# Context keys of the first cross attention moved ahead of the first self attention's stacks, and split part by part

## The diff under test

The planner puts the transposes of the normalized context (`ctx_turn`) and the keys of unit 1 (`ctx_keys`) ahead of all other steps as soon as the query of the second half of unit 0 is emitted; the second group of biases and `add_bias` come after the split of the keys. The split works on two column ranges of up to 802 instead of four of 401, first both pieces of part 1, then both of part 2, and the stores of part 1 wait for part 1 alone. Four early steps get unused matmuls ahead of them (4096 columns ahead of the first transpose of unit 0). Costs of the planner for the split and for the load change, so later steps can be ordered otherwise too.

```diff
--- before.py
+++ after.py
@@ -103,13 +103,13 @@
     "max": (0.15, ("DVE", 0.51)), "self_max": (0.21, ("DVE", 0.66)), "negated": (None, ("DVE", 0.66)),
     "neg": (0.1, ("ACT", 1.2)), "scores": (0.36, ("ACT", 1.03)), "values": (0.57,), "take": (None, ("ACT", 0.4)),
     "spread": (1.0, ("DVE", 0.58)), "o_turn": (0.2, ("ACT", 0.3)), "project": (0.25,), "mlp_out": (1.1,),
-    "hidden": (1.0, ("ACT", 1.5)), "ctx_split": (None, ("POOL", 3.0)), "ctx_ratio": (None, ("POOL", 8.0)),
+    "hidden": (1.0, ("ACT", 1.5)), "ctx_split": (None, ("POOL", 2.5)), "ctx_ratio": (None, ("POOL", 8.0)),
     "gates": (0.5, ("DVE", 1.0)), "biases": (1.0, ("DVE", 0.9)), "add_bias": (None, ("POOL", 5.0)), "gelu_set": (None, ("ACT", 1.28)), "exp_set": (None, ("ACT", 1.28)),
 }
 COST_OF_PART = {"ctx_values": 3 * ((1.03, ("ACT", 0.6)),) + ((0.3, ("ACT", 0.27)),),
                 "ctx_turn": 3 * ((0.56, ("ACT", 0.6)),) + ((0.15, ("ACT", 0.27)),),
                 "ctx_keys": 3 * ((0.87, ("ACT", 1.2)),) + ((0.15, ("ACT", 0.5)),)}
-DRAIN, HOP, LOAD = 0.12, 0.06, 17.0
+DRAIN, HOP, LOAD = 0.12, 0.06, 12.5
 TABLE = 1.28
 AT_ONCE = 0.08
 NEEDED_AHEAD = 4
@@ -182,7 +182,7 @@
     busy = {"PE": 0.0, "DVE": 5.5, "ACT": 0.0, "POOL": 8.0}
     end = {("turned", 1, s): 5.0 + 0.4 * s for s in range(HALVES)}
     end.update({("ctx_turn", "raw", c): 0.0 for c in range(TURNS_OF_CTX)})
-    end["ctx_normed",] = 8.0
+    end["ctx_normed",] = 0.0
     released = {"ring": [0.0] * 3, "st": [0.0] * 2}
 
     def norm_of(step):
@@ -319,9 +319,8 @@
     turns = [(u, s, n) for u in range(UNITS) for s in range(HALVES) for n in range(TURNS[u])]
     scored, summed, negs = [], [], []
     chains = [to_unit(0, s) for s in range(HALVES)]
-    biases_ = [("biases", 1), ("add_bias",)]
-    biases_ += [("ctx_turn", "L1", c) for c in range(TURNS_OF_CTX)] + [("ctx_keys", 1, c) for c in range(TURNS_OF_CTX)]
-    biases_ += [("ctx_split", 1, c) for c in range(CHUNKS)]
+    biases_ = [("ctx_turn", "L1", c) for c in range(TURNS_OF_CTX)] + [("ctx_keys", 1, c) for c in range(TURNS_OF_CTX)]
+    biases_ += [("ctx_split", 1, c) for c in range(CHUNKS)] + [("biases", 1), ("add_bias",)]
     last = (HALVES - 1, BATCHES - 1)
 
     extras = [(("ctx_values", 1, c), ("add_bias",), (1, 0, 0)) for c in range(TURNS_OF_CTX)]
@@ -365,8 +364,8 @@
                 if step[0] in ("spread", "o_turn", "project") and any(c[0] in ("spread", "o_turn", "project") for c in earlier):
                     continue
                 consider(0, step, k)
-        if biases_ and ("self_keys", 0, HALVES - 1) in end:
-            consider(0.5, biases_[0], "biases")
+        if biases_ and ("query", 0, 1) in end:
+            consider(-1 if biases_[0][0] in ("ctx_turn", "ctx_keys") else 0.5, biases_[0], "biases")
         if negs:
             consider(1, negs[0], "neg")
         if len(summed) < len(scored):
@@ -430,7 +429,7 @@
     return steps
 
 
-WARM = {}
+WARM = {("gates",): 1024, ("turn", 1, 0): 4096, ("turn", 1, 1): 512, ("self_keys", 0, 0): 1024}
 STEPS = plan()
 
 
@@ -802,8 +801,8 @@
 
                 turn_is_read(sp, last_of("ctx_keys", u))
                 store(u, 0)
-                sp.wait_ge(k_parts_ready, CHUNKS * (n + 1))
                 for part in (1, 2):
+                    sp.wait_ge(k_parts_ready, CHUNKS * n + 2 * part)
                     store(u, part)
                 if u == 1:
 
@@ -892,11 +891,15 @@
             def ctx_split(step):
 
                 _, u, c = step
-                at = slice(c * MXW, min((c + 1) * MXW, NC))
+                part, n = divmod(c, 2)
+                at = slice(n * 2 * MXW, min((n + 1) * 2 * MXW, NC))
                 turn_is_read(pool, last_of("ctx_keys", u))
-                link(pool.tensor_tensor(kf[:, at], kf[:, at], k_parts[:, 0, at], ALU.subtract))
-                link(pool.tensor_copy(k_parts[:, 1, at], kf[:, at]))
-                pool.tensor_tensor(k_parts[:, 2, at], kf[:, at], k_parts[:, 1, at], ALU.subtract).then_inc(k_parts_ready, 1)
+                if part == 0:
+                    link(pool.tensor_tensor(kf[:, at], kf[:, at], k_parts[:, 0, at], ALU.subtract))
+                    pool.tensor_copy(k_parts[:, 1, at], kf[:, at]).then_inc(k_parts_ready, 1)
+                    pool.wait_ge(k_parts_ready, CHUNKS * (STACK_RANK[u] - 1) + c + 1)
+                else:
+                    pool.tensor_tensor(k_parts[:, 2, at], kf[:, at], k_parts[:, 1, at], ALU.subtract).then_inc(k_parts_ready, 1)
 
             parts_of = {"start": start, "mask": mask, "ctx_root": ctx_root, "add_bias": add_bias,
                         "ctx_ratio": ctx_ratio_, "ctx_split": ctx_split}
```

## The program it belongs to

```python
# second block: x is (8, 256, 128), context is (8, 1601, 128), 16 heads of 8
q, k, v = split(modulate(_ln(x), shift_a, scale_a) @ W_qkv + b_qkv)
x = x + gate_a[:, None] * (attention(q, k, v) @ W_proj + b_proj)   # self unit 0
q_c = _ln(x) @ W_qc + b_qc
k_c, v_c = split(_ln(context) @ W_kvc + b_kvc)                      # does not depend on x
x = x + attention(q_c, k_c, v_c) @ W_cproj + b_cproj                # cross unit 1
x = x + gate_m[:, None] * mlp(modulate(_ln(x), shift_m, scale_m))
```

## The kernel as it stood

| | before |
|---|---|
| median of 3 runs | 493.79 us (491.44 to 495.13) |
| the profiled execution | 496.57 us |
| its span on the slowest core (core 3) | 494.7 us |
| spans of the eight cores | 480.3 to 494.7 us |
| PE busy | 439.6 us (89%) |
| VectorE (DVE) busy | 313.6 us (63%) |
| ScalarE (ACT) busy | 292.9 us (59%) |
| GpSimd (POOL) busy | 70.0 us (14%) |
| chain that ended last | PE 63%, DVE 14%, ACT 10%, DMA 6%, issue 4% |

### Profiler output for the unedited kernel

How to read it: one execution, slowest core, us unless ns; L and a number is a source line. 1 busy time by engine, 2 the same in 40 slices (tenths; PEclk the granted TensorE clock), 3 DMA queues, 4 the chain that set the end, 5 groups by cost and what they waited for, 6 DMA issues and landing times.

```text
span 494.7 us, 14232 instructions; the slowest of 8 cores (480.3 to 494.7 us)
## 1 busy us (share of the span) xinstructions
PE 439.6 (89%) x5729; PEld 263.9 (53%) x5729; DVE 313.6 (63%) x836; ACT 292.9 (59%) x419; POOL 70.0 (14%) x87
## 2 busy tenths in 40 slices
PE   1899989789999999888996989999997999899977
PEld 0487767456225556555653562365654565555654
DVE  2462542745768997720348487799876887689800
ACT  2323244865207877768667650387785778567694
POOL 4900802520780000000007000000000000000000
PEclk9989758999659999999999895799999999989999
DMA  8984000448457000000004670000000000000000
GB/s 219 320 292 97 5 1 1 100 103 263 104 121 246 2 3 3 1 3 3 2 2 99 131 238 0 2 3 3 3 2 3 1 3 3 1 3 3 7 3 8
DMA packets 9154, 29.76 MB, mean 60 GB/s; under 512 B 1010, under 2 KB 2035, under 8 KB 8580
## 3 DMA queue, kind: packets, MB, share of 16 engines
q1 hardware_dynamic: 8372, 27.18, 19.4%
q10 hardware_dynamic: 720, 1.67, 1.3%
HBM read 21.29 MB, written 9.20 MB: 62 GB/s over the span
## 4 chain that ended last, share of the span: by engine, by line
PE 63%; DVE 14%; ACT 10%; DMA 6%; issue 4%; POOL 2%; SPq 1%; ACTq 0%; POOLq 0%
PE banks L1264 15%; PE banks L1216 12%; PE st L933 6%; PE st L1243 6%; ACT probs L1496 6%; PE banks L1328 5%; DVE chunk_max L1736 4%; DMA k_stack<-stack_image 2%; DMA k_stack<-in_weights_first 2%; PE banks L1276 2%; PE banks L933 2%; DMA stack_image<-k_parts 1%; PE banks L1080 1%; DVE chunk_max L1742 1%; ACT q_stack L1489 1%
## 5 line engine op out<-in xcount | busy, mean ns | idle before, releaser
L1736 DVE TENSOR_REDUCE chunk_max<-banks 128x1 f32<-128x401 f32 (+1 forms) x384 | 198.3, 568 | 39.4 <-PE banks L1216 34.9
L1496 ACT ACTIVATE probs<-st 128x1024 f32<-128x1024 f32 x172 | 172.4, 1024 | 39.5 <-PE st L1243 36.1
L1264 PE MATMUL banks<-probs,v_ones 128*16 128x128 f32 (+1 forms) x2752 | 109.5, 278 | 8.9 <-ACT probs L1496 7.2
L1216 PE MATMUL banks<-k_stack,q_stack 64*128 64x401 bf16 (+1 forms) x384 | 107.3, 357 | 10.5 <-DVE chunk_max L1736 6.3
L1264 PEld LDWEIGHTS banks<-probs,v_ones 128*16 128x16 f32 (+1 forms) x2752 | 61.0, 96 | 34.2 <-ACT probs L1496 18.7
L1243 PE MATMUL st<-q_stack,k_stack 64*128 64x128 bf16 (+1 forms) x1248 | 66.2, 218 | 0.2 <-ACT q_stack L1489 0.2
L1216 PEld LDWEIGHTS banks<-k_stack,q_stack 64*128 64x128 bf16 x384 | 30.3, 94 | 65.0 <-issue 55.6
L1328 PE MATMUL banks<-const_bits 128*128 128x320 bf16 (+6 forms) x155 | 50.1, 381 | 7.2 <-DVE chunk_max L1736 2.9
L1243 PEld LDWEIGHTS st<-q_stack,k_stack 64*128 64x128 bf16 (+1 forms) x1248 | 44.0, 95 | 13.5 <-issue 8.6
L1489 ACT ACTIVATE q_stack<-banks 8x512 bf16<-8x512 bf16 x40 | 23.6, 589 | 46.2 <-PE banks L1232 45.6
L1328 PEld LDWEIGHTS banks<-const_bits 128*128 128x128 bf16 x155 | 14.7, 103 | 35.0 <-issue 31.3
(11 more groups left out here) (216 smaller groups left out, 470.1 us busy)
## 6 DMA issues: line engine op xcount, KB each, us to landing
k_stack<-stack_image SPq DMA_DIRECT2D x6, 1601.0 KB, 11.4
stack_image<-k_parts SPq DMA_DIRECT2D x18, 400.2 KB, 6.5
main_weights<-in_weights_main SPq DMA_DIRECT2D x1, 2304.0 KB, 26.3
const_bits<-in_const_bits SPq DMA_DIRECT2D x1, 1728.0 KB, 29.7
stack_image<-in_fixed_rows SPq DMA_DIRECT2D x8, 200.1 KB
k_stack<-in_weights_proto SPq DMA_DIRECT2D x1, 1408.0 KB, 17.4
k_stack<-in_weights_sequence SPq DMA_DIRECT2D x1, 1284.5 KB, 13.9
ctx_rows<-in_ctx_rows ACTq DMA_DIRECT2D x1, 832.0 KB, 13.8
```

What stands on the lines that cost most here:

```text
L1216: pe.matmul(free_bank(step)[:, 0:n], q_stack[head, pair, half(s)], stack(u)[head, pair, c * MXW:c * MXW + n], start=True, stop=True).then_ ...
L1264: ins = pe.matmul(ob[32 * k:32 * k + VW, (at % 2) * T + par * QH:(at % 2) * T + (par + 1) * QH], vx[VALUES_OF[u]][0:r, t, head, :], probs[ ...
L1496: act.activation(p, buf, ACT.Exp, scale=SCALE8).then_inc(st_read, 1)
L1736: dve.tensor_reduce(chunk_max[:, i, par, c:c + 1], buf[:, 0:min(MXW, NC - c * MXW)], AX.X, ALU.max).then_inc(ring_read["dve"], 1)
```

## A guess before measuring

The prediction took a serial stretch, not any engine's total, to bound the kernel where the change acts. Its terms, +6 - 6 + 2.5 - 4 - 5 - 1.5 = -8 us, gave 486 us, range 477 to 493 us.

## Measured

Change in run time: +1.3%.

| | before | after |
|---|---|---|
| median of 4 runs | 492.78 us (491.44 to 495.13) | 499.12 us (497.58 to 501.82) |
| the profiled execution (for before, not one of the four) | 496.57 us | 497.58 us |
| its span on the slowest core | 494.7 us | 495.8 us |
| spans of the eight cores | 480.3 to 494.7 us | 492.8 to 495.8 us |
| mean of the eight spans | 485.3 us | 494.2 us |

The kernel became slower: the ratio is 1.0131, 95% interval 1.0086 to 1.0176. The slowest cores of the two profiled executions are nearly equal (core 3 in both, and a favourable run of the changed kernel against an unfavourable one of the old), so core 3 alone would hide the loss. The mean of the eight spans grew by 8.9 us. Some executions fall into a slower state of the chip; the ratios, and means over several executions, leave these out, while the medians hold them all.

What follows compares the result with a forecast made beforehand.

Steps and rivals of the forecast that it cites:

- The split on GpSimd leaves the time of unit 0's maxima: Maxima of unit 0: the GpSimd split no longer runs beside them and stretches their small VectorE operations, estimated -1.5 us.
- its maxima no longer wait and fill VectorE's idle time beside the second half's chain: Unit 1: with its keys loaded before its queries, maxima run without waiting, in VectorE's idle time, about -5 us.
- The clock: Stacks of unit 0: if unused matmuls and dense key matmuls raise the clock, 12 us of stacks shrink by about 4.
- So maxima of unit 0 start about when they did: Unit 0: its maxima were to start about as early as before and then run without interruption.
- +6 for the moved context work: Ahead of the stacks of unit 0: context transposes and keys, moved there, cost about 6 us.
- +2.5 for the unused matmuls: Ahead of the first transpose: 4096 unused columns take 3.4 us, TensorE idle for only about 1 us, so +2.5 us.
- -4 for the clock: Stacks of unit 0: the gain of about 4 us if the clock rises there.
- -6 and -1.5 us: Maxima of unit 0: -6 us as context work no longer sits between them, -1.5 us as the GpSimd split leaves.
- Keys of the first cross unit stored some 15 us earlier: Unit 1: its keys are stored some 15 us earlier, so their load has landed before its queries are there.
- The rest of the kernel keeps its rate: Everything outside the listed terms: no change in speed forecast.
- The way to slower: Clock stays half through moved keys and stacks, unit 0 some 8 us late, reordering gains nothing: 499 us; slower by over 1%: 0.07.

## Looking back

### Why the prediction was wrong

The forecast was 486 us, 8 us faster; the kernel took 499.12 us against 492.78 us, 6.3 us slower.

**The main cause.** With the first cross unit's keys moved forward, the keys of the second cross unit slid forward too, into the stretch in which the query of the first cross unit's second half is made. GpSimd began to split them at 118.07 us instead of 126.77 us (core 3), in operations of up to 1.7 us, beside three short VectorE operations on the critical path, the split of that query. VectorE was held until each GpSimd operation ended, 4.3 us instead of 0.9 us, TensorE waited for it, and the clock, which fell from 2.4 to 1.2 GHz on all eight cores, stayed down: of the stage of the first 32 maxima of this unit, 18.9 us were at half clock instead of 4.1 us, and the stage took 29.1 us instead of 18.2 us (means over the cores). With a single wait added that lets GpSimd start behind the query split, and nothing else changed, the stage took 21.3 us and the kernel 493.22 us, ratio 0.9991 (0.9955 to 1.0027) to the kernel before: the loss is gone.

Two things limit this account. The same keys also delayed the query before VectorE came to it: TensorE and ScalarE worked on them, and on maxima, first, so that it was split 7.0 us after its normalized rows instead of 2.5 us. That delay remains when the wait is added; with the keys placed behind the second half's stacks it is 3.7 us, and the kernel took 491.59 us. And the hold-up does not start every fall of the clock: on four of the eight cores the clock had fallen up to 2.8 us before it began, and with the wait added it still fell there on six, but on five of them for 3.4 us only.

The Trainium skill, "SBUF — State Buffer", section "SBUF: two separate sides", says of the port pair that VectorE and GpSimd share: it is "an exclusive lock, not a bandwidth split", held for the whole instruction. The trace agrees: 1.57, 0.82 and 1.72 us beside GpSimd operations of 1.70, 0.85 and 1.6 us, against 0.29, 0.23 and 0.29 us alone, and with GpSimd operations on half as many columns the three took 1.9 us together.

Point by point:

- *"The split on GpSimd leaves the time of unit 0's maxima, ... an estimated -1.5 us", and "its maxima no longer wait and fill VectorE's idle time beside the second half's chain: about -5 us".* These terms, the keys' split leaving the maxima of the first self unit and the first cross unit's maxima filling idle time, are the step that failed. The forecast saw that the split and VectorE's short operations disturb each other, but followed only the split that leaves, not the next one that moves into its place, nor that one's keys. The idle VectorE time beside the second half's chain, seen as room for maxima, was also the stretch in which short VectorE operations were on the chain. The first maximum did start 5.5 us earlier on average; the 32 of them then took 10.9 us more, so where 5 us less were forecast they ended 5.5 us later.
- *The clock.* The forecast treated the clock as an effect at the front alone, worth 4 us in the stacks of the first self unit. There it was right in kind: from 50 us to the first maximum core 3 was at half clock for 6.8 us instead of 20.5 us, the mean core for 2.1 instead of 14.9 us, and the stacks ran at full clock on all cores. The half clock came back in the first cross unit instead. What it costs there is set by the fillers: without the unused matmuls ahead of these maxima, the clock was still at half for 16.3 us of the stage, but each maximum took about 0.49 us instead of 0.82 us, and the kernel took 491.44 us.
- *"So maxima of unit 0 start about when they did".* This does not follow from the forecast's own terms up to there: +6 for the moved context work, +2.5 for the unused matmuls and -4 for the clock make +4.5 us. The mean of the eight cores agrees with the terms: the maxima of the first self unit started 4.0 us later (86.1 against 82.1 us). Core 3 shows only 1.5 us (85.4 against 83.9 us), as it reached the gates, at the start of this part, 2 us earlier than in the kernel before. About 4.5 us came back by the last sums of that unit, where -6 and -1.5 us were forecast, so unit 0 ended 0.5 us earlier on the mean, not the 3 us or so that the terms give.
- *Keys of the first cross unit stored some 15 us earlier, so that their load is no longer waited for.* Right: the stores began at 76.49 us instead of 92.15 us and the load was issued at 92.21 us, 21 us ahead of the first maximum, and it landed within 13.4 us.
- *"The rest of the kernel keeps its rate".* Not quite: behind the first cross unit's first sums the changed kernel lost 2.5 us more on the mean of the cores. Part of it lies in the second self unit, which also has a split of keys beside it: from its first to its last sums the kernel took 16.1 us instead of 12.9 us, and with the split by parts alone, in the old order, 15.5 us. The rest is open.
- *The way to slower.* It was put at 499 us, close to what was measured, but by luck: half clock was its core in the wrong place, as it was to stay down through the moved keys and the first self unit's stacks, which ran at 1.00.

With the second cross unit's keys placed only behind the second half's stacks, the rest of the change took 491.59 us, ratio 0.9943 (0.9911 to 0.9976). Of the 8 us of the forecast about 3 us were thus there to be had even without the collision.

By the time of the slowest core the split by parts and the new order are each harmless alone: the split alone in the old order took 493.99 us (ratio 1.0014), the new order with the old split 491.39 us (0.9963). Only together did they cost 1.3%. The average core does pay for the split alone: the mean of the eight spans was 488.2 us against 485.2 us. With the old split in the new order the hold-up was 1.9 us, the clock still fell and 18.5 us of the stage were at half clock, yet the kernel took 7.7 us less than the changed one; the mean core had 2.7 us of this at the first cross unit's first sums, part of the rest lies in the second self unit (13.6 us between its sums), and what remains is open.

### What to carry to other kernels

When work is moved forward, follow what moves up behind it: the queue of filler work slides too, and the question is which engine it now meets: here GpSimd met VectorE, and before that the same keys stood ahead of the query on TensorE and ScalarE. Where GpSimd and VectorE both work on SBUF, keep GpSimd's operations short or make them wait until VectorE's short operations of a chain are done; one wait was worth 5.9 us here, and the old split, on half as many columns at a time, 7.7 us. A stall on TensorE should be priced with the clock that may fall or stay down with it, and on all cores, since the one core that a page shows may be the exception.

### What the runs showed of the hardware that was not expected

- Fillers that are meant to hold the clock up became the limit once it had fallen: from 134 to 146 us TensorE was busy for all of the time at 0.50, one maximum every 0.82 us; with these fillers left out VectorE made one every 0.49 us at the same clock. The Trainium skill, "TensorE: Matmul & The Clock Gate", section "Part 1: The HAM clock gate", says that "activity releases the throttle". Here the trace does not agree: a TensorE that it shows busy for 6.00 of 6 us stayed at 0.50 for these 12 us, and the measurement decides.
- A held VectorE operation shows as a long operation, not as idle time: VectorE's busy time from 122 to 128 us is 4.59 of 6 us, of which about 2.5 us is holding. That a cast of 128x128 takes 0.82 us instead of 0.23 us is the sign to look for.
- The clock falls core by core: one execution of the kernel before had two cores at half clock in the stage of the 32 maxima and six at full, a difference of 22.6 against 16.7 us.
